# Output projection in three fp32r passes, its first group inside the attention; value spread of a recurrence stacked into one pass

### Which function is being tuned?

```python
# RWKV: the recurrence, per head of 16 channels
a = k_l[..., :, None] * v_l[..., None, :]
out = jnp.einsum('bhs,bhst->bht', r_l, faaaa * a + s)
s_new = a + w_l[..., None] * s
...
# perceiver: keys and values of the context and of x, attention, output projection, norm, MLP
h = jnp.concatenate([x, latents], axis=1)
kv = (h @ kv_w + kv_b).reshape(b, p + k_len, NH, DH, 2)
...
attn_out = attn_out @ out_w + out_b + residual
out = rmsnorm(attn_out, postnorm_w)
out = jax.nn.gelu(out @ mlp_w1 + mlp_b1) @ mlp_w2 + mlp_b2
return out + residual
```

### Which lines change?

- Value spread: a new buffer, v_dup, is loaded from DRAM with every 32 rows of values twice. ScalarE makes v_hi and v_low from it, GpSimd adds them to v_pair, whose 64-row blocks hold the high part above the low part, and one fp32r matmul over 64 rows replaces two over 32.
- Bonus: VectorE adds it when it empties the summed states from PSUM, in place of the four matmuls with an identity that added it in PSUM; it also weighs it, in place of ScalarE and GpSimd.
- Context: stores are issued by ScalarE, no longer by SyncE, the chunk of the last tile moves behind the recurrence, and the channel mixing's lead now holds those of two sequences.
- Output projection: three fp32r passes in place of one fp32 product. The first group's runs in attention steps 50, 51, 54 and 55, its mean square in step 58, and the rest of its norm in the steps after. The product of the value bias with the output weights moves into the channel mixing's lead.
- Mean square in this norm: VectorE adds the four tiles of squares, and one matmul replaces four.
- MLP: three hidden buffers in place of four; the next group's projection comes after f = 6, not f = 3; its weights load in another order.

The core of the diff:

```diff
-                for i in (2 * h, 2 * h + 1):
-                    rows_i = slice(32 * i, 32 * i + 32)
-                    mm(bank[i][:, 0:GT], pick_r[rows_i, q, :], v_hi2[T % 2][rows_i, :], start=True, stop=False)
-                    last = mm(bank[i][:, 0:GT], pick_r[rows_i, q, :], v_lo2[T % 2][rows_i, :], start=False, stop=True)
+                for j in range(2):
+                    rows_j = slice(64 * j, 64 * j + 64)
+                    last = mm(bank[2 * h + j][:, 0:GT], pick_r[rows_j, q, :], v_pair[T % 2][rows_j, h, :], start=True, stop=True)
...
-                    last = mm(bank[4][32 * i:32 * i + 32, 0:GT], window[:, col:col + 32], ring[X % RING][:, i, :], start=q == 0, stop=False)
-                if q == 3:
-                    pe.wait_ge(bonus_ready.sem, T + 1)
-                    for i in range(4):
-                        last = mm(bank[4][32 * i:32 * i + 32, 0:GT], ident[:, 32 * i:32 * i + 32], bonus, start=False, stop=True)
+                    last = mm(bank[4][32 * i:32 * i + 32, 0:GT], window[:, col:col + 32], ring[X % RING][:, i, :], start=q == 0, stop=q == 3)
...
-                        if U >= QUADS:
+                        if QUADS <= U < ALL_UNITS - QUADS:
                             context(U // QUADS - 1, U % QUADS * HALF + h)
...
+                i = VECS.index("v_b") * CT
+                for ct in range(CT):
+                    for kt in range(CT):
+                        last = mm(bank[5][:, ct:ct + 1], w_o[2][:, kt, ct * P:(ct + 1) * P], vec[:, i + kt:i + kt + 1], start=kt == 0, stop=kt == CT - 1)
+                last.then_inc(ob_full.sem, 1)
...
+                    ctx_keys(SEQS - 2, 1)
+                    ctx_keys(SEQS - 2, 2)
                 if g is not None:
                     for ct in (2, 3):
...
                 if g is None:
-                    for i in (1, 2):
+                    for m in range(CT):
+                        ctx_keys(SEQS - 1, m)
+                    for i in range(3):
                         ctx_values(SEQS - 1, i, (0, 1, 2, 3))
...
+            def load_values(T):
...
+                if T > 0:
+                    sp.wait_ge(v_lo_set.sem, T)
+                src = rec_mid[1, ct, :, g * GT:(g + 1) * GT - 1].rearrange("(h p r) n -> p r h n", h=HALF, p=2)
+                for p in range(2):
+                    for d in range(2):
+                        row = 64 * p + 32 * d
+                        sp.dma_start(v_dup[row:row + 32], src[p]).then_inc(v_in.sem, 16)
...
-                    for m in range(CT):
-                        store_ctx_keys(T - 1, m)
                     store_y(T - 1)
-                    for n in range(3):
-                        store_ctx_values(T - 1, n)
...
+                if s == SEQS - 5:
+                    sp.wait_ge(k_full.sem, CT * GROUPS)
+                    for p in range(2):
+                        sp.wait_ge(o_stored[p].sem, 16 * 5)
+                    sp.dma_start(attn_s[2], group_cols(o_mid, 0)).then_inc(attn_in.sem, 16)
+                    sp.dma_start(mid, group_cols(x_mid, 0)).then_inc(attn_in.sem, 16)
...
-                    for p in range(2):
-                        sp.wait_ge(o_stored[p].sem, 16 * 7)
-                    sp.dma_start(attn, group_cols(o_mid, 0)).then_inc(attn_in.sem, 16)
-                    sp.dma_start(res_in, group_cols(x_mid, 0)).then_inc(attn_in.sem, 16)
...
+            def out_chunk(ps, g, ct):
+                cols = slice(ct * P, (ct + 1) * P)
+                for kt in range(CT):
+                    last = exact(ps[:, 0:GT], (w_o[0][:, kt, cols], w_o[1][:, kt, cols]), (attn_s[0][:, kt, :], attn_s[1][:, kt, :]),
+                                 kt == 0, kt == CT - 1)
...
+            def mean_square(ps, g):
+                pe.wait_ge(folded.sem, folded.at(g))
+                mm(ps[:, 0:GT], mean_ones, square_sum, start=True, stop=True).then_inc(ms_full.sem, 1)
...
+            def first_group(M):
+                if M in FIRST_OUT:
+                    ct = FIRST_OUT.index(M)
+                    if ct == 0:
+                        pe.wait_ge(wo_lo.sem, wo_lo.at(0))
+                        pe.wait_ge(attn_lo.sem, attn_lo.at(0))
+                    if M % CT == 2:
+                        pe.wait_ge(v_set.sem, M // CT + 2)
+                    else:
+                        pe.wait_ge(resid_ready.sem, ct)
+                    out_chunk(bank[7], 0, ct)
+                if M == FIRST_MS:
+                    pe.wait_ge(v_set.sem, SEQS)
+                    mean_square(bank[7], 0)
 
             pe.wait_ge(pads_set.sem, pads_set.per)
...
 
 
-            await_weights(pe, "kv", 2)
             pe.wait_ge(o_done.sem, STEPS)
 
             def project_out(g):
 
-                pe.wait_ge(attn_in.sem, 32 * g + 32)
...
-                    last = mm(ps[:, 0:GT], mean_ones, square_c[:, kt, :], start=kt == 0, stop=kt == CT - 1)
-                rf.filled(last, "ms")
+                    if ct >= 2:
...
-                        mean_square(g + 1)
-            i = VECS.index("v_b") * CT
-            for ct in range(CT):
-                for kt in range(CT):
-                    last = mm(bank[5][:, ct:ct + 1], w_o[:, kt, ct * P:(ct + 1) * P], vec[:, i + kt:i + kt + 1], start=kt == 0, stop=kt == CT - 1)
...
-            project_out(0)
-            mean_square(0)
+                    if not last_group and f == 9:
+                        mean_square(bank[6], g + 1)
...
-                act.wait_ge(bonus_full.sem, T + 1)
-                af(bonus, bank[5][:, 0:GT], ACT.Copy).then_inc(bonus_out.sem, 1)
...
+                    act.wait_ge(v_lo_set.sem, T)
+                af(v_hi[:, :, 1:GT], v_dup, ACT.Copy, scale=sign).then_inc(v_hi_set.sem, 1)
+                af(v_low[:, :, 1:GT], v_dup, ACT.Copy, scale=is_low).then_inc(v_hi_set.sem, 1)
 
             def split_ctx(s):
...
+                act.wait_ge(ctx_kept.sem, ctx_kept.at(s, i + 1))
+                if i < CT:
+                    act.dma_start(k_mid[s, :, i, :], k_out[i]).then_inc(ck_stored.sem, 16)
+                else:
+                    act.dma_start(v_mid[s, :, i - CT, :], v_out[i - CT][0:KT_W, :]).then_inc(cv_stored[i - CT].sem, 16)
 
             def high_ctx_w(m):
...
+            def high_attn(g):
+                act.wait_ge(attn_in.sem, 32 * g + 32)
+                af(attn_s[0], attn_s[2], ACT.Copy).then_inc(attn_hi.sem, 1)
+            def first_group(M):
+                if M == 6:
+                    high_out_w()
+                if M == FIRST_OUT[0] - 4:
+                    high_attn(0)
+                if M == FIRST_OUT[3] + 1:
+                    norm_c(0)
+                if M == FIRST_MS + 1:
+                    root_c(0, True)
+                if M == FIRST_MS + 5:
+                    high_mid(0)
+                if M == STEPS:
+                    high_w(0)
 
             act.wait_ge(x3_stored.sem, 16 * GROUPS)
             act.wait_ge(q_stored.sem, 16 * GROUPS)
...
+                pool.wait_ge(v_hi_set.sem, v_hi_set.at(T))
+                if T >= 2:
+                    pool.wait_ge(vals_full.sem, vals_full.at(QUADS * (T - 1) - 1))
+                tt(v_pair[T % 2], v_low, v_hi.bitcast(F32), ALU.add).then_inc(v_lo_set.sem, 1)
 
             def low_ctx(s):
...
+                if s == 1:
+                    pool.wait_ge(wo_hi.sem, wo_hi.at(0))
+                    tt(w_o[1], w_o[2], w_o[0].bitcast(F32), ALU.subtract).then_inc(wo_lo.sem, 1)
+                if s == 12:
+                    pool.wait_ge(attn_hi.sem, attn_hi.at(0))
+                    tt(attn_s[1], attn_s[2], attn_s[0].bitcast(F32), ALU.subtract).then_inc(attn_lo.sem, 1)
...
-                    pool.wait_ge(hid_used.sem, hid_used.at(g, max(f - 3, 0)))
-                    tt(hid_hi[f % 4], hid[f % 4], one.broadcast_to([P, GT]), ALU.mult).then_inc(hid_hi_set.sem, 1)
+                    pool.wait_ge(hid_used.sem, hid_used.at(g, max(f - HID + 1, 0)))
+                    tt(hid_hi[f % HID], hid[f % HID], one.broadcast_to([P, GT]), ALU.mult).then_inc(hid_hi_set.sem, 1)
...
+            def add_bonus(T):
+                dve.wait_ge(summed.sem, QUADS * (T + 1))
...
+                v.tensor_tensor(y_out[:, T % 2, :], bank[4][:, 0:GT], bonus, ALU.add).then_inc(y_ready.sem, 1)
+            def weigh_bonus(T):
...
...
+                    for h in range(HALF):
+                        outer(U, h)
+                        scan(U, h)
+                if q == 2 and T > 0:
+                    add_bonus(T - 1)
+                if q == 2 and T < TILES:
+                    if T > 0:
...
+            def fold(g):
+                dve.wait_ge(sq_ready.sem, sq_ready.at(g))
+                v.tensor_reduce(square_sum, square_c.rearrange("p c n -> p n c"), mybir.AxisListType.X, ALU.add).then_inc(folded.sem, 1)
...
+            def first_group(M):
+                if M in FIRST_OUT:
+                    residual(bank[7], 0, FIRST_OUT.index(M))
+                if M == FIRST_OUT[3] + 2:
+                    fold(0)
```

(193 more changed lines are left out.)

241 lines of the change are left out of this document (109 added, 132 removed).

### What did one profiled run look like?

One profiled execution on the slowest core, in us unless ns is written; L12 is line 12 of the kernel. 1 busy time (PEld: TensorE's weight loads), 2 busy tenths in 40 slices (PEclk: granted clock), 3 DMA queues, 4 the chain that ended last, 5 costly groups with the idle time before them and its releaser, 6 DMA issues.

```text
span 1820.3 us, 26815 instructions
## 1 busy us (share of the span) xinstructions
PE 1661.3 (91%) x10608; PEld 1294.9 (71%) x10608; DVE 1050.2 (58%) x1788; ACT 708.8 (39%) x1487; POOL 519.7 (29%) x262
## 2 busy tenths in 40 slices
PE   4799999689999999989898978999999879999998
PEld 2678788466666666656787766766766658898998
DVE  3826535467887888855655543777878634322221
ACT  2343442422322223324333244788787722221211
POOL 0504404387777777710000011011000001111121
PEclk7698898799999999989989988999999879999999
DMA  4020220823343343222202025534443440202010
GB/s 164 18 91 37 73 87 29 311 85 110 115 142 110 114 142 99 88 96 95 77 21 84 20 90 143 129 113 113 110 120 99 154 153 1 72 1 72 0 36 19
DMA packets 115042, 165.27 MB, mean 91 GB/s; under 512 B 25072, under 2 KB 95344, under 8 KB 114928
## 3 DMA queue, kind: packets, MB, share of 16 engines
q1 hardware_dynamic: 113120, 162.07, 27.9%
q10 hardware_dynamic: 1808, 1.62, 0.3%
HBM read 106.78 MB, written 56.89 MB: 90 GB/s over the span
## 4 chain that ended last, share of the span: by engine, by line
PE 78%; DVE 9%; issue 5%; ACT 3%; DMA 2%; POOL 2%; SPq 0%; DVEq 0%; POOLq 0%; ACTq 0%
PE ps_all L729 19%; PE ps_all L731 17%; PE ps_all L730 17%; PE ps_all L1053 3%; PE ps_all L1042 3%; PE ps_all L1128 3%; PE ps_all L829 3%; PE ps_all L817 2%; PE ps_all L1069 2%; DVE masked_s L1890 2%; PE ps_all L818 1%; PE ps_all L760 1%; DVE mixed_lo L1682 1%; ACT probs L1459 1%; DMA res_in<-x_mid 1%
## 5 line engine op out<-in xcount | busy, mean ns | idle before, releaser
L1609 POOL TENSOR_TENSOR ring<-ring,rec_in 128x1600 f32<-128x1600 f32 x64 | 232.8, 3637 | 104.0 <-DVE ring L1741 104.0
L1741 DVE TENSOR_TENSOR_SCAN ring<-rec_in,ps_all 128x400 f32<-128x400 f32 x256 | 238.8, 974 | 8.5
L1459 ACT ACTIVATE probs<-masked_s,row_min 100x472 f32<-100x472 f32 x256 | 174.3, 682 | 61.7 <-DVE row_min L1890 60.5
L1890 DVE CUSTOM_DVE_ANT_0 masked_s<-ps_all,mask_r 100x472 f32<-100x472 f32 x256 | 155.4, 645 | 63.3 <-PE ps_all L1042 63.3
L1732 DVE TENSOR_TENSOR ps_all<-rec_in,ps_all 128x792 f32<-128x792 f32 x128 | 124.6, 973 | 109.4 <-ACT ps_all L1276 109.4
L1644 POOL TENSOR_TENSOR hid_hi<-hid,one 128x400 fp32r<-128x400 f32 x64 | 54.7, 855 | 354.2 <-ACT hid L1528 354.2
L1958 DVE TENSOR_TENSOR hid_lo<-hid,hid_hi 128x400 fp32r<-128x400 f32 x64 | 36.8, 575 | 200.2 <-POOL hid_hi L1644 200.2
L1528 ACT ACTIVATE hid<-ps_all,vec 128x400 f32<-128x400 f32 x64 | 38.1, 596 | 258.2 <-PE ps_all L731 258.2
L1558 POOL TENSOR_TENSOR mixed_raw<-mixed_raw,ext 128x1600 f32<-128x1600 f32 x16 | 68.0, 4282 | 211.5 <-DVE mixed_raw L1695 211.5
L1053 PE MATMUL ps_all<-heads_sb,probs 100*124 100x100 f32 x1024 | 111.9, 252 | 7.4 <-ACT pT L1465 4.9
L1053 PEld LDWEIGHTS ps_all<-heads_sb,probs 100*124 100x124 f32 x1024 | 96.9, 139 | 22.5 <-issue 11.2
(11 more groups left out here) (286 smaller groups left out, 4131.8 us busy)
## 6 DMA issues: line engine op xcount, KB each, us to landing
rec_mid<-rec_out SPq DMA_DIRECT2D x16, 800.0 KB, 3.6
rec_in<-rec_mid SPq DMA_DIRECT2D x16, 800.0 KB, 4.5
v_mid<-v_out SPq DMA_DIRECT2D x48, 248.0 KB
val_sb<-v_mid SPq DMA_DIRECT2D x16, 744.0 KB
k_mid<-k_out SPq DMA_DIRECT2D x64, 182.0 KB, 3.4
key_sb<-k_mid SPq DMA_DIRECT2D x16, 728.0 KB, 5.5
ctx_raw<-ctxT SPq DMA_DIRECT2D x16, 722.0 KB, 8.2
w_raw<-w_mlp SPq DMA_DIRECT2D x8, 1024.0 KB, 10.6
```

What stands on the lines that cost most here:

```text
L1459: af(probs[M % 2 * 4 + a][0:LEN, 0:KEYS], masked_s[a][0:LEN, :], ACT.Exp, bias=row_min[0:LEN, M % 2, a:a + 1], scale=-1.0, accum_out=row_s ...
L1609: tt(ring[U % RING], ring[U % RING], spread(rec_in[T % CT][:, 2, :], 1, 4), ALU.mult).then_inc(weighed.sem, 1)
L1741: last = v.tensor_tensor_scan(ring[U % RING][:, i, :], w, bank[i][:, 0:GT], 0.0, ALU.mult, ALU.add)
L1890: v.tensor_tensor_reduce(masked_s[a][0:LEN, :], bank[a][0:LEN, 0:KEYS], mask_r[s % 2][0:LEN, :], 1.0, MASKED, ALU.add, ALU.min, accum_out= ...
```

### What were the times without the change?

| | us |
|---|---|
| median of 3 runs | 1821.67 (1819.69 to 1822.68) |
| the profiled execution | 1822.12 |
| its span | 1820.3 |
| TensorE matmul busy | 1661.3 (91%) |
| VectorE busy | 1050.2 (58%) |
| ScalarE busy | 708.8 (39%) |
| GpSimd busy | 519.7 (29%) |

### What did the forecast say?

The prediction took TensorE to bound the kernel wherever the change touches it. Its terms, -38 + 14 + 5 - 33 + 12 - 9 - 6 = -55 us, rounded up to -59, gave 1762 us, range 1728 to 1798.

### Faster or slower?

The edit cost 2.1% of the run time.

The kernel became slower: 1857.18 us (1855.75 to 1863.75, 4 runs) against 1820.68 us (4 runs), a ratio of 1.0208 with a 95% interval of 1.0191 to 1.0226. The forecast was 1762 us.

The account below looks back on a forecast made before the run.

Parts of the forecast that it names:

- The recurrence's forecast: Recurrence: half the spread passes and the bonus products go, VectorE becomes the limit; 2.5 us over 15 tiles, minus 38 us.
- The term for TensorE: Recurrence: TensorE saves 3.3 us a tile by one stacked spread pass and 0.9 by dropping the bonus products.
- The strongest way to the other side: Four small value loads a tile and ScalarE's stores delay 16 state starts by 5 us, attention 30; about 1835 us, slower 0.09.
- The context that moved behind the recurrence: Before the channel mixing: the last tile's context chunk, 84 passes of 0.17 us, comes back, plus 14 us.
- 5 for the bias: Channel mixing's lead: the bias products, 7.0 us, move there, partly into idle time, plus 5 us.
- The gap between attention and MLP: Between attention and MLP: bias, projection, the wait for mid_lo and mean square leave the path, minus 33 us.
- The attention: Attention: it takes in 48 passes, 8 us, and some vector work, plus 12 us.
- The MLP: MLP: three projections fall from 32.9 to 24 us, minus 9; three quarters of their mean-square products go, minus 6.
- a warm clock: MLP start: without the idle stretch in which the clock fell, the sum of -55 us is rounded up to -59.

### Why was the prediction wrong?

**The main cause.** The kernel became slower because the stacked value pair of the next tile is made by GpSimd at a late place in its queue: behind the low part of the next context and the weighing of the tile's third unit. TensorE can't begin the next tile without it, and waited 45.6 us for it in 16 waits (6.2 of them for the first tile, where the faster kernel waits as long). With that one instruction moved ahead of the two others (the early pair) the kernel took 1803.91 us and not 1857.18, and was 0.8% faster than before the change (ratio 0.9917, 0.989 to 0.9943). The recurrence accounts for it: 436 us before, 456 after, 405 with the early pair.

**The step that failed.** The prediction priced the recurrence by busy time: TensorE gives up half its spread passes and the bonus products, VectorE gets two instructions more, the larger of the two sums is the new time of a tile, 38 us less in all. That holds only if every producer is ready when the fuller engine asks. GpSimd was left out of the sum, although the diff moved its instruction from the second to the fourth unit's turn and made it wait for two ScalarE instructions. Its 30 us were harmless as busy time, not as position. The Trainium skill, PSUM — Partial Sum Buffer, section "Engine vs sequencer instructions", says that the queues of ScalarE, VectorE and GpSimd are strictly first in, first out; the trace agrees: the pair starts within 0.1 us of the end of the weighing ahead of it, with its inputs ready some 12 us earlier (v_low, the second of them, ended at 558.6 us, the pair began at 570.8).

```profile
557.65 0.95 ACT L1348 ACTIVATE v_low<-v_dup,is_low 128x798 f32<-128x798 f32 x1
570.81 1.90 POOL L1674 TENSOR_TENSOR v_pair<-v_low,v_hi 128x800 fp32r<-128x800 f32 x1
```

**The loss was more than the wait.** From the first scan to the last weighing the kernel had 64 us without a matmul, with the early pair 29; the same 1964 matmul records were busy 393 us and 376. So of the 52 us between the two stretches 35 are idle time and 17 slower matmuls, at a mean granted clock of 0.90 against 0.94. From one tile's first scan to the next's, a tile took 25.1 us with the early pair. In the kernel of the change it took 27.6 to 27.7 us up to 515 us, with waits of 2.5 us and the clock still at 1.00; from there on each such wait was followed by a stretch at 0.50, the 1.2 GHz level, and a tile took 28.7 to 30.5 us. The prediction had no term for either.

**The recurrence's forecast came near once the pair was in time, but not by its mechanism.** With the early pair the stage took 405.1 us against 436.2 before the change: minus 31, where 38 were forecast. The forecast took 4.2 us a tile from TensorE (3.3 of the spread, 0.9 of the bonus), so that VectorE became the limit and 2.5 us a tile were left. The trace shows 2.1 us a tile (27.0 to 27.5 us before, 25.1 with the early pair) and, by the profile, TensorE still as the limit: it was busy 40.00 of 40 us at clock 1.00, VectorE 36.56, and the chain of waits from 480 to 640 us holds TensorE's matmuls alone. The term for TensorE was too large. The 104.4 us of the spread are the busy times of two groups, which count twice where their passes overlap; from the start of one matmul to the next, between 480 and 640 us, the spread took 4.5 us a tile in the kernel before and 3.0 us stacked, and the bonus products had taken 0.8, so that 2.3 us went. That the 2.1 us of the trace and the 2.5 of the forecast lie close together is luck.

**The strongest way to the other side had the wrong mechanism.** It named value transfers into a single buffer and stores issued by ScalarE. Both were still there in the run that was faster, and its value transfers landed even later (4.8 us in the median against 2.7). Nor does its sum come out: 16 delays of 5 us and 30 us in the attention, on top of the forecast of 1762, give 1872 us and not 1835.

**The context that moved behind the recurrence**, 14 us and 5 for the bias, forecast as plus 19: the channel mixing with its lead grew by 17.6, and TensorE's busy time in it by 13.2 (292.9 to 306.1). Right.

**The gap between attention and MLP**, forecast as minus 33: it shrank from 45.0 to 13.2 us, minus 31.8. Right.

**The attention**, forecast as plus 12, grew by 31.0. The term was 8 us of passes and 4 of vector work, and for the steps that hold this work, from step 50 on, its size is right: they took 11 us longer. What it left out is a queue again: ScalarE reached the high part of the attention output 10.8 us before the loads that it waits for had landed, TensorE did nothing from 1410 to 1420 us and then ran at half clock, and the steps from 46 to 50 took 14 us longer than before the change. Taking that instruction two steps later (on top of the early pair) cut the wait to 3.1 us and this loss to 6.8 us; the kernel took 1795.4 us, a ratio to before of 0.9848, where the early pair alone had 0.9917 on another chip. Issuing the residual's load earlier did not shorten the kernel (1856.0 us), because the load of the attention output then took 15 us to land and was waited for. The other 6 us were lost ahead of step 46, 3.4 of them in step 7, in which ScalarE makes the high part of the output weights (1.9 us); no run tests whether that is why. In the last 60 us of the attention before the change TensorE was busy 53 us, VectorE 49 and ScalarE 48, so there was little room for more work. Which of the added instructions costs most was not tried.

**The MLP**, forecast as minus 15 and some 4 for a warm clock, gave 5.0. TensorE's busy time in it fell by 7.4 us (322.5 to 315.1), about half of the 15, and its idle time grew by 2. The stage starts before its weights are split: three waits for their low parts took 11.0 us in all, where the kernel before waited 2.6 for them. And it did not start warm: the clock was 0.85 in its first 20 us (0.92 before the change), after an end of the attention in which TensorE was busy 30 of 40 us (1480 to 1520 us). The idle stretch had only moved ahead.

Altogether the forecast's sum was off by 58 us in the recurrence, 19 in the attention, 14 in the MLP and 3.5 ahead of the first scan, where it had no term. The first decided the sign.

### What carries over to other kernels?

When a change halves the work of the fullest engine, look next at who makes its input, and at what stands ahead of that producer in its own queue; a queue's order matters as soon as the consumer asks earlier. Put what the next tile starts with ahead of what only later units of this tile need. And price work that goes into a stage by that stage: one in which several engines are nearly full pays for more than the added matmuls, and a load that an in-order queue reads must have landed before its turn comes. Read a saving from one matmul's start to the next, for the busy times of two groups whose matmuls overlap add up to more than the time they take.

### What did the runs show of the hardware?

A wait of some 2.5 us of TensorE at the end of a tile was followed by a granted clock of 0.50 in some tiles and not in others. In the kernel of the change four such waits (at 400, 428, 455 and 483 us) left the clock at 1.00, and each of the ten from 511 us on was followed by a stretch at 0.50; after the one at 540 us TensorE did 14 matmuls in 4 us where it did 25 at 1.00. The first lines are the waits (us, times, longest) and the clock from 378 to 514 us; the fifth of the waits is that at 511 us.

```profile
PE ps_all L850 <- POOL v_pair L1674: 12.4, 5, 2.5
```

```profile
378.00:514.00 136.00, 123.61 (x659) 81.03 (x660) 113.96 (x127) 40.31 (x89) 103.39 (x35) 1.00 0.45 141
```

The Trainium skill, TensorE: Matmul & The Clock Gate, Part 1 "The HAM clock gate (the "warmup" mystery)", says that the throttled state is the default and that activity releases it; the rows agree, with 0.50 from 544 to 548 us, behind the standstill, and 1.00 from 552 to 572 us, after matmuls without a gap.

Three fp32r passes were cheaper than one fp32 product in this kernel: at clock 1.00 a pass of 364 columns took 0.17 us of TensorE's time in the chain and one of 400 columns 0.18, so three of these 0.54, while the fp32 products of the three groups in the MLP before the change took 32.9 us / 48 = 0.69 us each.
